# Turning the third norm's rows without a split, and a new order of VectorE's work in the attention substeps

## The edit

GpSimd's split and the buffer `e3s` are gone. TensorE turns two blocks of `e3` (float32) instead of four, ScalarE copies them to the high parts of `tokens_turned`, and VectorE subtracts those from bank 6 to give the low parts. In VectorE's queue the scaled values, this subtraction, the results taken back and the statistics are now a function `close`. It is called for substep `c - 1` after both maxima of substep `c` (in the lead, at the end of its own substep). The norms move behind the reciprocal, ahead of the last two low parts of `z`.

```diff
@@ -993,7 +993,7 @@
     vk = raw.take(4, D)
     vz = w.take(2, 2 * HP, QUAD)
     ot = w.take(2, 2, P)
-    e3, e3s = w.take(2, 2 * P), w.take(2, 2, 2 * P)
+    e3 = w.take(2, 2 * P)
     e4, e4t = w.take(2, D), w.take(2, 2, S)
     neg, sums, rec = w.take(2, 2 * HP), w.take(2, 2 * HP), w.take(2, 2 * HP)
     st, mv, ve, rs = (w.take(2, 4, n) for n in (6, 2, 1, 1))
@@ -1080,15 +1080,6 @@
                         pool.wait_ge(eps_in, q + 1)
                         pool.tensor_tensor(rs[:, i, r, :], ve[:, i, r, :], k.half_neg, ALU.pow
                                            ).then_inc(rstd, 1)
-                q, r = seq_ahead(g, c, 1)
-                if q is not None:
-                    pool.wait_ge(ln3[4], q + 1)
-                    wait(pool, t3_in, q - 1)
-                    pool.sem_inc(k.paced)
-                    pool.tensor_copy(e3s[:, r % 2, 0, :].bitcast(F32R), e3[:, r % 2, :]).then_inc(split, 1)
-                    pool.wait_ge(split, 2 * q + 1)
-                    pool.tensor_tensor(e3s[:, r % 2, 1, :], e3[:, r % 2, :], e3s[:, r % 2, 0, :], ALU.subtract
-                                       ).then_inc(split, 1)
                 while isinstance(n, int) and asked < SEQS and asked < 4 * (n + 2):
                     gather(asked)
                     asked += 1
@@ -1136,12 +1127,11 @@
                         mm.then_inc(z_in[i], 1)
                 q, r = seq_ahead(g, c, 2)
                 if q is not None:
-                    pe.wait_ge(split, 2 * q + 2)
+                    pe.wait_ge(ln3[4], q + 1)
                     wait(pe, t3_out, q)
                     wait(pe, t4_out, 2 * seqs_until(g, c - 6))
-                    for i in range(4):
-                        mm = pe.transpose(bank[6][:, S * i:S * (i + 1)],
-                                          e3s[:, r % 2, i // 2, P * (i % 2):P * (i % 2) + P], k.ident)
+                    for i in range(2):
+                        mm = pe.transpose(bank[6][:, S * i:S * (i + 1)], e3[:, r % 2, P * i:P * (i + 1)], k.ident)
                     mm.then_inc(t3_in, 1)
                 q, r = seq_behind(g, c, 4)
                 if q is not None:
@@ -1219,8 +1209,8 @@
                 if q is not None:
                     act.wait_ge(t3_in, q + 1)
                     wait(act, s_in[1], n - j)
-                    act.copy(et[:, r // HG, :, S * j:S * (j + 1)],
-                             bank[6][:, :].rearrange("p (a b) -> p a b", a=4)).then_inc(t3_out, 1)
+                    act.copy(et[:, r // HG, AH:BH + 1, S * j:S * (j + 1)],
+                             bank[6][:, 0:2 * S].rearrange("p (a b) -> p a b", a=2)).then_inc(t3_high, 1)
                 q, r = seq_behind(g, c, 4)
                 if q is not None:
                     act.wait_ge(t4_in, q + 1)
@@ -1241,69 +1231,46 @@
                 dve.memset(e4t[DB:DB1, r, 1, :], 1.0).then_inc(ones_set, 1)
             dve.wait_ge(vz_set, 2)
 
-            for g, c in substeps(dve):
+            def add_expert(q):
+
+                if isinstance(q, int):
+                    dve.wait_ge(y_dma[y_part(q)], y_all(y_part(q)))
+                dve.scalar_tensor_tensor(H[:, q, :], y[:, q, :], k.pmax[:, qa_col(q)], H[:, q, :],
+                                         ALU.mult, ALU.add).then_inc(hy, 1)
+
+            def statistics(q, r):
+
+                dve.wait_ge(hy, q + 1)
+                dve.sem_inc(k.paced)
+                dve.bn_stats(st[:, 0, r, :], H[:, q, :]).then_inc(ln3[0], 1)
+
+            def spread(q, r, i, lns):
+
+                dve.wait_ge(lns[0], q + 1)
+                dve.sem_inc(k.paced)
+                dve.bn_aggr(mv[:, i, r, :], st[:, i, r, :]).then_inc(lns[1], 1)
+
+            def close(g, c, lead):
+
                 n, half, j = C * g + c, (c // HG) % 2, c % HG
                 par = c % 2
-                if on(n):
-                    for odd in range(2):
-                        dve.wait_ge(s_in[odd], n + 1)
-                        dve.tensor_reduce(neg[:, par, HP * odd:HP * (odd + 1)],
-                                          bank[odd][:, :].rearrange("p (a b) -> p a b", a=HP),
-                                          X, ALU.max, negate=True).then_inc(maxed[odd], 1)
-                q, r = seq_ahead(g, c, 1)
-                if q is not None:
-                    dve.wait_ge(ln3[3], q + 1)
-                    wait(dve, split, 2 * q - 2)
-                    dve.tensor_scalar(e3[:, r % 2, 0:D], H[:, q, :], mv[:, 0, r, 0:1], rs[:, 0, r, :],
-                                      ALU.subtract, ALU.mult)
-
-                    dve.tensor_scalar(e3[:, r % 2, D:2 * P], H[:, q, DA:D], mv[:, 0, r, 0:1], rs[:, 0, r, :],
-                                      ALU.subtract, ALU.mult).then_inc(ln3[4], 1)
-                q, r = seq_behind(g, c, 3)
-                if q is not None:
-                    dve.wait_ge(ln4[3], q + 1)
-                    wait(dve, t4_in, q - 1)
-                    dve.tensor_scalar(e4[:, r % 2, :], H[:, q, :], mv[:, 1, r, 0:1], rs[:, 1, r, :],
-                                      ALU.subtract, ALU.mult).then_inc(ln4[4], 1)
-                qa, ra = seq_ahead(g, c, 0)
-                if qa is not None:
-                    if isinstance(qa, int):
-                        dve.wait_ge(y_dma[y_part(qa)], y_all(y_part(qa)))
-                    dve.scalar_tensor_tensor(H[:, qa, :], y[:, qa, :], k.pmax[:, qa_col(qa)], H[:, qa, :],
-                                             ALU.mult, ALU.add).then_inc(hy, 1)
...
-                if qa is not None:
-                    dve.wait_ge(hy, qa + 1)
-                    dve.sem_inc(k.paced)
-                    dve.bn_stats(st[:, 0, ra, :], H[:, qa, :]).then_inc(ln3[0], 1)
                 if on(n):
                     q = 4 * g + HG * (c // 4) + j
                     dve.wait_ge(recip, n + 1)
                     wait(dve, vk_out, q + 1)
                     wait(dve, pv_in, n - 1)
-                    v = vk[:, HG * (c // 4) + j, 96 * half:96 * half + 96]
+                    v = vk[:, HG * ((c // 4) % 2) + j, 96 * half:96 * half + 96]
                     dve.tensor_tensor(vz[:, par, :, 0:HO].rearrange("p (a b) o -> p a b o", a=2),
                                       v.rearrange("p (b a o) -> p a b o", a=2, b=HP),
                                       rec[:, par, :].rearrange("p (a b) -> p a b", a=2).unsqueeze(3).to_broadcast(
                                           [P, 2, HP, HO]), ALU.mult).then_inc(vz_out, 1)
-
+                q, r = seq_ahead(g, c, 2)
+                if q is not None:
+                    dve.wait_ge(t3_high, q + 1)
+                    cols = slice(S * j, S * (j + 1))
+                    dve.tensor_tensor(et[:, r // HG, AL:BL + 1, cols],
+                                      bank[6][:, 0:2 * S].rearrange("p (a b) -> p a b", a=2),
+                                      et[:, r // HG, AH:BH + 1, cols], ALU.subtract).then_inc(t3_out, 1)
                 wait(dve, back_in, min(n - 1, N) if isinstance(n, int) else n - 1)
                 wait(dve, vk_in, seqs_until(g, c + 3))
                 wait(dve, r_in, seqs_until(g, c - 6))
@@ -1320,16 +1287,78 @@
                 q, r = seq_behind(g, c, 5)
                 if q is not None:
                     dve.tensor_copy(k.rd[:, q, :], bank[5][:, 448:448 + RD]).then_inc(r_out, 1)
+                qa, ra = seq_ahead(g, c, 0)
+                if qa is not None and not lead:
+                    statistics(qa, ra)
                 qb, rb = seq_behind(g, c, 2)
                 if qb is not None:
                     dve.wait_ge(added, n - 1)
                     dve.sem_inc(k.paced)
                     dve.bn_stats(st[:, 1, rb, :], H[:, qb, :]).then_inc(ln4[0], 1)
-                for q, r, i, lns in ((qa, ra, 0, ln3), (qb, rb, 1, ln4)):
-                    if q is not None:
-                        dve.wait_ge(lns[0], q + 1)
-                        dve.sem_inc(k.paced)
-                        dve.bn_aggr(mv[:, i, r, :], st[:, i, r, :]).then_inc(lns[1], 1)
+                if qa is not None and not lead:
+                    spread(qa, ra, 0, ln3)
+                if qb is not None:
+                    spread(qb, rb, 1, ln4)
+
+            def low_part(i, n, half, j):
+
+                zz, two = z[1 - half], slice(2 * j, 2 * j + 2)
+                b = bank[2 + i][:, :].rearrange("p (a b) -> p a b", a=2)
+                if i < 2:
+                    dve.wait_ge(high_out[i], n + HG + 1)
+                    dve.tensor_tensor(zz[:, 1, i, two, :], b, zz[:, 0, i, two, :], ALU.subtract
+                                      ).then_inc(z_out[i], 1)
+                else:
+                    dve.wait_ge(high_out[i], 2 * (n + HG + 1))
+                    dve.tensor_tensor(zz[DB:P, 2, 0, two, :], b[0:DB], zz[0:DB, 2, 0, two, :],
+                                      ALU.subtract)
+                    dve.tensor_tensor(zz[0:DB, 2, 1, two, :], b[DB:P], zz[DB:P, 2, 1, two, :],
```

(48 more changed lines are left out.)

## The program it belongs to

```python
def _layernorm(x, axis=-1, eps=1e-05):
    m = jnp.mean(x, axis=axis, keepdims=True)
    v = jnp.var(x, axis=axis, keepdims=True)
    return (x - m) / jnp.sqrt(v + eps)
...
    def _L1_attn_ref(e_s, Wqk, Wvk):
        import jax, jax.numpy as jnp
        qe = jnp.einsum('bsd,hed->bhse', e_s, Wqk)
        scores = jnp.einsum('bqd,bhkd->bhqk', e_s, qe)
        ak = jax.nn.softmax(scores, axis=2)
        ws = jnp.einsum('bhqk,bkd->bhqd', ak, e_s)
        hk = jnp.einsum('bhqd,hod->bhqo', ws, Wvk)
        Bq, Hh, Q, O = hk.shape
        return jnp.transpose(hk, (0, 2, 1, 3)).reshape(Bq, Q, Hh * O)
...
    h = h + _L1_attn_ref(_layernorm(h, axis=-1), L1_attn_Wqk, L1_attn_Wvk)
```

## The kernel as it stood

| | before |
|---|---|
| median of 3 runs | 1093.13 us (1090.54 to 1096.42) |
| the profiled execution's own time | 1092.47 us |
| its span in the trace | 1090.6 us |
| TensorE matmul busy | 995.2 us (91%) |
| TensorE weight load busy | 899.9 us (83%) |
| VectorE busy | 619.1 us (57%) |
| ScalarE busy | 594.5 us (55%) |
| GpSimd busy | 268.1 us (25%) |
| mean granted TensorE clock | 0.959 of full speed |

### One profiled run, no edit

One profiled execution on the slowest core, in us unless ns is written; L12 is line 12 of the kernel. 1 busy time (PEld: TensorE's weight loads), 2 busy tenths in 40 slices (PEclk: granted clock), 3 DMA queues, 4 the chain that ended last, 5 costly groups with the idle time before them and its releaser, 6 DMA issues. The chain is left out here.

```text
span 1090.6 us, 24923 instructions
## 1 busy us (share of the span) xinstructions
PE 995.2 (91%) x7474; PEld 899.9 (83%) x7475; DVE 619.1 (57%) x1652; ACT 594.5 (55%) x2079; POOL 268.1 (25%) x487
## 2 busy tenths in 40 slices
PE   4989999448999999499999999999999999769998
PEld 3778988448999998488888888888888988549997
DVE  2434666613111111377777777777777776576675
ACT  1324444223434343277777777777777777565562
POOL 6522455617000000356321212122121211100000
PEclk9999999859999999699999999999999999879999
DMA  7459300171111110012000000000000000000001
GB/s 183 112 187 313 96 29 28 53 202 33 41 42 41 40 40 26 18 34 56 16 2 1 0 0 0 0 0 0 0 0 0 0 1 2 1 1 30 26 26 37
DMA packets 37373, 46.70 MB, mean 43 GB/s; under 512 B 5220, under 2 KB 33086, under 8 KB 36546
## 3 DMA queue, kind: packets, MB, share of 16 engines
q1 hardware_dynamic: 24722, 30.76, 9.4%
q0 software_dynamic: 4608, 9.44, 3.2%
q10 hardware_dynamic: 7984, 5.76, 1.7%
HBM read 28.11 MB, written 14.75 MB: 39 GB/s over the span
## 5 line engine op out<-in xcount | busy, mean ns | idle before, releaser
L1204 ACT ACTIVATE wz_a<-bank,attend_free 128x128 f32<-128x128 f32 x512 | 181.4, 367 | 121.7 <-DVE attend_free L1250 120.1
L1131 PE MATMUL bank<-tokens_turned,wz_high_and_b 128*128 128x256 f32 x384 | 108.2, 282 | 0.7 <-ACT tokens_turned L1222 0.7
L1133 PE MATMUL bank<-tokens_turned,wz_low 128*128 128x256 f32 x384 | 108.8, 283 | 0.0
L1132 PE MATMUL bank<-tokens_turned,wz_high_and_b 128*128 128x256 f32 x384 | 108.2, 282 | 0.0
L1134 PE MATMUL bank<-tokens_turned,wz_high_and_b 128*128 128x256 f32 x384 | 108.1, 281 | 0.0
L1135 PE MATMUL bank<-tokens_turned,wz_high_and_b 128*128 128x256 f32 x384 | 107.4, 280 | 0.0
L1204 ACT ACTIVATION_READ_ACCUMULATOR wz_a<-bank,attend_free 128x1 f32 x512 | 104.3, 204 | 0.0
L937 ACT ACTIVATE turned<-bank 128x384 f32<-128x384 f32 x78 | 37.4, 491 | 119.9 <-PE bank L908 119.9
L907 PE MATMUL bank<-turned 128*128 128x128 f32 x468 | 94.8, 285 | 4.6 <-issue 2.7
L1078 POOL TENSOR_TENSOR attend_free<-attend_free,keep 128x1 f32<-128x1 f32 x64 | 12.1, 190 | 350.0 <-DVE attend_free L1332 350.0
L1284 DVE TENSOR_TENSOR z<-bank,z 64x512 fp32r<-64x512 f32 x64 | 43.8, 684 | 90.7 <-ACT z L1217 90.7
(11 more groups left out here) (306 smaller groups left out, 2816.5 us busy)
## 6 DMA issues: line engine op xcount, KB each, us to landing
wide<-in_w_e SPq DMA_DIRECT2D x4, 1152.0 KB
sorted_x<-wide SPq DMA_DIRECT2D x1, 3744.0 KB, 12.4
turned<-sorted_x SPq DMA_DIRECT2D x39, 96.0 KB, 1.9
sorted_y<-turned ACTq DMA_DIRECT2D x39, 96.0 KB, 1.6
wide<-in_w_e SPq DMA_DIRECT2D x4, 768.0 KB
out<-forward_free SPq DMA_DIRECT2D x32, 96.0 KB, 1.6
keep<-rows SPq DMA_DIRECT2D x16, 189.0 KB
wz_a<-in_wz SPq DMA_DIRECT2D x1, 1632.0 KB, 7.4
```

The lines of the kernel that those rows point to most:

```text
L1131: pe.matmul(o, wz[:, 0, m], src[:, AH, :], start=True, stop=False)
L1132: pe.matmul(o, wz[:, 0, m], src[:, AL, :], start=False, stop=False)
L1133: pe.matmul(o, wz_low[:, m], src[:, AH, :], start=False, stop=False)
L1204: ins = act.activation(probs[:, par, a, :], bank[i][:, S * p:S * (p + 1)], ACT.Exp, bias=neg[:, par, a:a + 1], accum_out=sums[:, par, a:a ...
```

## A guess before measuring

The prediction took TensorE to bound the attention stage. From 1093.1 us, it added 24 for waits ahead of projections and took off 8.3 for removed transposes, giving 1109 us, between 1102 and 1116.

## Measured

The kernel now needs 1.2% more time.

| | before | after |
|---|---|---|
| median | 1092.2 us (6 runs, 1089.3 to 1096.42) | 1104.7 us (6 runs, 1100.35 to 1106.94) |
| ratio | | 1.012, 95% interval 1.0095 to 1.0144 |
| span in the trace | 1090.6 us | 1103.2 us |
| mean granted TensorE clock | 0.959 | 0.963 |

A forecast was written before the change was run, and what follows sets the result against it.

The forecast's parts named there:

- TensorE sets the pace of the stage: Attention stage: TensorE is busy all the time at full clock, VectorE about three quarters, so changes to TensorE's queue count.
- A wait of 1.6 us in 15 substeps, 24 us: Projections at substeps 2, 6, ... 58: TensorE waits for second maximum, value multiplication and low-part subtraction; 24 us lost.
- Two transposes saved, 0.13 us each: Third norm: two of four TensorE transposes go for each of 32 sequences, saving 8.3 us.
- GpSimd's split is off the path: Third norm's rows: removing GpSimd's split was claimed to gain no time, as TensorE sets the pace.
- The earlier maxima bring nothing: Steady part of attention: ScalarE can begin exponentials sooner, but TensorE waits for none of them, so no gain.
- GpSimd's savings off the path in the steady part too: Attention stage: work taken from GpSimd was claimed to bring no gain, since TensorE sets the pace.

## Review

### Why the prediction was right, and where its terms were off

The change made the kernel 12.5 us slower. The main cause is the place of one VectorE instruction. The subtraction that makes the low parts of the turned tokens stands in the closing work of its substep (scaled values, results taken back, statistics), and so behind both maxima of the next substep's scores, while TensorE needs its result at once for that substep's projections. In the trace TensorE waits for it in fifteen substeps of the steady part, 1.28 us idle each time, with the projection 1.67 us behind the last score matmul instead of 0.23. Moving that one instruction ahead of the maxima brought the changed kernel from 1104.7 to 1081.5 us; doing it twice brought it to 1110.5.

Point by point:

- **TensorE sets the pace of the stage: right.** It was busy for the whole of a 60 us window before, and after for all but its waits.
- **A wait of 1.6 us in 15 substeps, 24 us: the place, the chain and the count were right, and the size came out partly by cancelling errors.** The trace shows 15 such waits that cost 1.54 to 1.56 us each, 23.4 us at most. The forecast had added up whole durations to 1.5 us and 0.1 for handovers. From start to start the chain is 1.44 us: the second maximum starts 0.20 us behind the moment at which the projection would have started, the multiplication 0.61 behind that, the subtraction only 0.16 later, since an instruction of VectorE starts before the one ahead is through (the multiplication lasts 0.25), then 0.42 for the subtraction and 0.05 until the projection. The 0.10 to 0.12 us by which the projection's first matmul then holds back its second was no term of the forecast. The subtraction took 417 ns; 420 had been estimated from the 350 of a 192-column copy.
- **Two transposes saved, 0.13 us each: the size was off.** Four took 0.52 us, but two take 0.32, so the pair that is gone was worth 0.20 us (0.22 by the length of the substeps), 6.4 to 7.0 us over 32 sequences and not 8.3: the mean of the four charged to each a fixed part that stays. The Trainium skill, page "TensorE: Matmul & The Clock Gate", section "Part 4: PE-mode transpose", tells of about 275 ns for a 128x128 transpose in one kernel's context. The trace agrees for the median length of one transpose (272 ns, float32), but 0.10 us is what one more adds here.
- **"GpSimd's split is off the path": wrong for the lead of the attention stage, which was left out of the sum.** From the experts' last matmul to the first scores it took 28.3 us before and 24.0 after, 4.3 us less. TensorE's wait for the first normed rows fell from 13.7 us (for GpSimd's split) to 10.6 (for VectorE's norm itself). The forecast was +15.9 us and +12.5 were measured; the lead alone is more than that distance, and the transposes, worth less than forecast, go the other way.
- **"The earlier maxima bring nothing", and GpSimd's savings off the path in the steady part too: nearly right as terms of this sum, wrong as a picture of the kernel.** With the two transposes and their subtraction alone, in VectorE's old order, the kernel took 1099.4 us, 18 us more than the 1081.5 of the new order with the subtraction ahead: the maxima then start behind a longer closing work, and TensorE waits at its scores for ScalarE's copy of the high parts of `z`, sixteen times and up to 1.4 us. TensorE's busy time of 100% had hidden that the loop of VectorE and ScalarE (maxima, exponentials, that copy, closing work) had no slack. And the new order alone, with GpSimd's split kept, took 1112.6 us, because the split stood in GpSimd's queue behind work on the variances that waits for statistics closed later. With the split ahead of that work it took 1088.3 us, 0.4% less than the kernel before. The Trainium skill, page "PSUM — Partial Sum Buffer", section "Engine vs sequencer instructions", calls the queues of ScalarE, VectorE and GpSimd strict first-in, first-out; the trace agrees, with GpSimd idle for 6.76 us, during the last 5.28 of which rows lay ready to be split.

Summed for the stretch from first to last scores: 23.4 us of waits, less 30 x 0.20 = 6.0 for the transposes there, less 1.8 for the new order (476.2 us with that order alone and the split ahead, 478.0 before, from one trace each) gives +15.6; measured +16.1, and the rest stays open. The 1.1 us ahead of the stage belong to no part of the change: the experts' last matmul started between 432.1 and 436.8 us in the traces of all seven kernels, whose code for that part is the same.

### What to carry to other kernels

When work moves behind something in an engine's queue, ask of each single instruction who needs its result and when: one of 0.42 us, put behind two maxima, cost 23 us, and with the others left where they were put the same change gains 11 us. An engine that shows no idle time hides chains with no slack; before a change that shortens its work, follow the longest loop through the other engines. With the two transposes and their subtraction in VectorE's old order, a loop longer by 0.3 to 0.4 us in two rounds turned TensorE's saving of 0.2 us a sequence into waits of about 1 us. And what is saved by leaving out some of a row of like instructions is what each adds, not the mean of the row.

### What the runs showed that was not expected

The first projection matmul behind a wait of 1.28 us holds the next one back for 0.22 to 0.24 us instead of 0.12, at full granted clock, all fifteen times. Its own weight load started only together with it (both at 605.21 us), where without the wait it starts 0.23 us ahead, and the next weight load started 0.11 us behind that; whether this is the cause was not tried. And two halves of a change can each cost time alone (1112.6 us for the order, 1099.4 for the transposes with their subtraction, against 1092.2) for reasons that the other half removes, while together (1104.7) they have a cost that neither has alone; undoing halves alone would not have named the cause here, while moving the one instruction did.
